# The shared expert's last product computed in the final PSUM sums

### What does this kernel compute?

```python
x = _layernorm(x + _L0_attn_ref(x, ...), axis=-1)
x = _layernorm(x + _L0_xattn_ref(x, ctx_1024, ctx_1024, ...), axis=-1)
x = _layernorm(x + _L0_ffn_ref(x, ...), axis=-1)

# _L0_ffn_ref: 4 of 32 experts for each token, weights topk_w summing to 2.5
gate_vals = silu(einsum('th,eih->tei', tokens, gate_w))
up_vals = einsum('th,eih->tei', tokens, up_w)
expert_out = einsum('tei,ehi->teh', gate_vals * up_vals, down_w)
sel = take_along_axis(expert_out, topk_idx[:, :, None], axis=1)
mixed = (sel * topk_w[:, :, None]).sum(1)
sg = silu(einsum('bsh,ih->bsi', hidden_states, shared_gate_w))
su = einsum('bsh,ih->bsi', hidden_states, shared_up_w)
shared = einsum('bsi,hi->bsh', sg * su, shared_down_w)
return mixed + shared
```

### Which lines change?

The shared expert's last product (`pe_shared_out`, `vec_acc`) leaves the first stage, and with it the pipeline's last step. The inner values `hs` are stored to DRAM instead of `base`, loaded back in the second stage, and multiplied with `w_shared_out` into the PSUM banks of the third stage: for the first eight groups ahead of the loads, for the others when their bank is free. TensorE then adds two of the four routed parts, and VectorE the other two. The token's own value is added to each of its four expert rows as they are evacuated, so that it counts four times; the routing weights, the shared expert's values and the norm's epsilon are scaled to match. The evacuation with this sum moves from ScalarE to VectorE, and the copy of an expert's gate and up weights from VectorE to ScalarE. Some PSUM banks of the setup get other numbers.

```diff
-        def pe_shared_out(e, i):
-            e.wait_ge(SEM["v_hs"], i + 1)
...
-            for t in range(T):
-                for k in range(DK):
-                    m = e.matmul(bank[0][:, t * D:(t + 1) * D], hs[:, k, t * P:(t + 1) * P], w_shared_out[:, k, :],
-                                 start=k == 0, stop=k == DK - 1)
-            m.then_inc(SEM["p_shout"], 1)
...
         def pe_pTb(e, i):
             e.wait_ge(SEM["a_shb"], i + 1)
+            after(e, SEM["a_q"], min(i + 1, nseq))
             after(e, SEM["a_vo"], min(i + 2, nseq))
-            after(e, SEM["v_acc"], i - 2)
...
         def pe_out(e):
-            def bases(g):
-                e.matmul(sum_rows(g), ident, base_rows(g), start=True, stop=False)
...
+            def shared(g):
+                j, n = OUTS[g]
+                for t in range(n):
+                    for k in range(DK):
+                        e.matmul(sum_rows(g)[:, t * D:(t + 1) * D],
+                                 hs_sb[:, (j + t) // T, k, (j + t) % T * P:(j + t) % T * P + P],
+                                 w_shared_out[:, k, :], start=t == 0 and k == 0, stop=False)
...
             for g in range(len(OUTS)):
+                if g >= 8:
+                    e.wait_ge(SEM["v_sum"], g - 7)
+                    shared(g)
                 e.wait_ge(SEM[f"ld_f{g % STEPS}"], 16 * (g // STEPS + 1))
-                after(e, SEM["v_sum"], g - 7)
-                for k in range(TOPK - 1):
-                    m = e.matmul(sum_rows(g), ident, part(g, k), start=k == 0 and g >= 8, stop=k == TOPK - 2)
+                for k in range(2):
+                    m = e.matmul(sum_rows(g), ident, part(g, k), start=False, stop=k == 1)
                 m.then_inc(SEM["p_sum"], 1)
...
             def sums(g):
-                if g >= 8:
-                    ch(e.tensor_tensor(part(g, 3), part(g, 3), base_rows(g), ALU.add))
+                ch(e.tensor_tensor(part(g, 3), part(g, 2), part(g, 3), ALU.add))
...
-        def act_yb(e, b, u):
+        def act_wgu(e, b, u, w):
             n = number(b, u)
-            e.wait_ge(SEM["p_down"], n + 1)
-            after(e, SEM[f"st_y{n % YS}"], 16 * (n // YS))
-            e.activation(yb[n % YS][:, :], bank[6 + u % 2][:, 0:D], ACT.Copy, scale=rowsb[n % ROWS][:, D:D + 1])\
-                .then_inc(SEM["a_yb"], 1)
+            after(e, SEM["p_gu"], n - WG + 1)
+            e.activation(wgu[u % WG][:, :], w_flat[:, bass.ds(w, DK * D)], ACT.Copy).then_inc(SEM["a_wgu"], 1)
...
             for n in range(BLOCKS):
...
                 if left > 2:
                     act_gb(e, b, u + 2)
-                act_yb(e, b, u)
+                if left > WG:
+                    act_wgu(e, b, u + WG, w.pop(n + WG))
...
-        def vec_wgu(e, b, u, w):
+        def vec_yb(e, b, u):
             n = number(b, u)
-            after(e, SEM["p_gu"], n - WG + 1)
-            e.tensor_copy(wgu[u % WG][:, :], w_flat[:, bass.ds(w, DK * D)]).then_inc(SEM["v_wgu"], 1)
+            e.wait_ge(SEM["p_down"], n + 1)
+            after(e, SEM[f"st_y{n % YS}"], 16 * (n // YS))
+            e.scalar_tensor_tensor(yb[n % YS][:, :], bank[6 + u % 2][:, 0:D], rowsb[n % ROWS][:, D:D + 1],
+                                   rowsb[n % ROWS][:, 0:D], ALU.mult, ALU.add).then_inc(SEM["v_yb"], 1)
...
             for n in range(BLOCKS):
...
                 if left > 1:
                     vec_hb(e, b, u + 1)
-                if left > WG:
-                    vec_wgu(e, b, u + WG, w.pop(n + WG))
+                vec_yb(e, b, u)
...
-        def vec_acc(e, i, ch):
...
-            for t in range(T):
-                m = e.scalar_tensor_tensor(acc_sb[:, t, :], bank[0][:, t * D:(t + 1) * D], 0.5, x2[i % 2][:, t, :],
-                                           ALU.mult, ALU.add)
...
-            def store_acc(e, i):
+            def store_hs(e, i):
+                e.wait_ge(SEM["v_hs"], i + 1)
+                e.dma_start(inner[:, i * DK * S:(i + 1) * DK * S], hs[:, :, :].rearrange("p k s -> p (k s)"))\
+                    .then_inc(SEM["st_hs"], 16)
```

More of the change, by code:

```diff
@@ L32 @@
     "a_gb", "a_hg", "a_k", "a_norm", "a_num", "a_pTa", "a_pTb", "a_pr", "a_prT", "a_q", "a_sc", "a_sha", "a_shb",
-    "a_tanh", "a_v", "a_vo", "a_x1", "a_x1T", "a_x2", "a_x2T", "a_xbT", "a_yb", "a_z", "g_frs", "g_iota", "g_pow1",
-    "g_pow2", "g_row", "g_rs1", "g_rs2", "g_xc", "g_xc2", "ld_base", "ld_cT", "ld_const", "ld_qk", "ld_vo", "ld_w",
+    "a_tanh", "a_v", "a_vo", "a_wgu", "a_x1", "a_x1T", "a_x2", "a_x2T", "a_xbT", "a_z", "g_frs", "g_iota", "g_pow1",
+    "g_pow2", "g_row", "g_rs1", "g_rs2", "g_xc", "g_xc2", "ld_cT", "ld_const", "ld_hs", "ld_qk", "ld_vo", "ld_w",
     "ld_we", "ld_x", "ld_xT", "p_av1", "p_av2", "p_den", "p_down", "p_gu", "p_k", "p_out2", "p_pTa", "p_pTb",
[L36 to L40, removed]
+    "p_prT", "p_q", "p_rank", "p_router", "p_s1", "p_s2", "p_setup", "p_sg", "p_spread", "p_su", "p_sum", "p_tab",
+    "p_v", "p_vo", "p_x1T", "p_x2T", "p_xbT", "p_z", "st_hs", "st_rowa", "st_rowb", "st_zrow", "v_adr", "v_bk",
+    "v_const", "v_fve", "v_h1", "v_hb", "v_hb1", "v_hs", "v_idx", "v_idx1", "v_key", "v_msel", "v_mx", "v_mxa",
+    "v_mxb", "v_nblk", "v_nmr", "v_o", "v_onehot", "v_own", "v_r", "v_rden", "v_rep", "v_route", "v_setup", "v_sha",
+    "v_shb", "v_sum", "v_tab", "v_ve1", "v_ve2", "v_yb", "v_zrow",
     *(f"{n}{u}" for n in ("ld_f", "st_out") for u in range(STEPS)),
@@ L87, in build @@
     y = nc.dram_tensor("y", (TOPK * N + BLOCKS * P, D), F32).ap()
-    base = nc.dram_tensor("base", (N, D), F32).ap()
+    inner = nc.dram_tensor("inner", (P, nseq * DK * S), F32).ap()
     ctx = ExitStack()
@@ L188, in build @@
         hs = sa("hs", [P, DK, S])
-        acc_sb = sa("acc_sb", [P, T, D])
         row = sa("row", [P, TOPK, T, RW])
@@ L227, in build @@
         yb = [sb(f"yb{u}", [P, D]) for u in range(YS)]
-        base_sb = sb("base_sb", [P, TILES, D])
+        hs_sb = sb("hs_sb", [P, nseq, DK, S])
         f4 = [w_flat[:, u * TOPK * FT * D:(u + 1) * TOPK * FT * D].rearrange("p (k t d) -> p k t d", k=TOPK, t=FT)
@@ L280, in pe_setup @@
                 for k in range(DK):
-                    e.matmul(bank[3][:, db * D:(db + 1) * D], w_attn[:, k, 0, db * P:(db + 1) * P],
+                    e.matmul(bank[2][:, db * D:(db + 1) * D], w_attn[:, k, 0, db * P:(db + 1) * P],
                              w_attn[:, k, 1, :], start=k == 0, stop=k == DK - 1)
@@ L285, in pe_setup @@
                     for k in range(DK):
-                        m = e.matmul(bank[4][:, 2 * j + db:2 * j + db + 1], w_attn[:, k, 1 - j, db * P:(db + 1) * P],
+                        m = e.matmul(bank[3][:, 2 * j + db:2 * j + db + 1], w_attn[:, k, 1 - j, db * P:(db + 1) * P],
                                      b_attn[:, k, j:j + 1], start=k == 0, stop=k == DK - 1)
@@ L290, in pe_setup @@
             for k in range(DK):
-                e.matmul(bank[6][:, 0:1], rep[:, k, 0, :], b_attn[:, k, 1:2], start=k == 0, stop=k == DK - 1)
+                e.matmul(bank[5][:, 0:1], rep[:, k, 0, :], b_attn[:, k, 1:2], start=k == 0, stop=k == DK - 1)
             e.wait_ge(SEM["ld_vo"], 16)
@@ L294, in pe_setup @@
                 for k in range(DK):
-                    m = e.matmul(bank[5][:, db * D:(db + 1) * D], w_attn[:, k, 2, db * P:(db + 1) * P],
+                    m = e.matmul(bank[4][:, db * D:(db + 1) * D], w_attn[:, k, 2, db * P:(db + 1) * P],
                                  w_attn[:, k, 3, :], start=k == 0, stop=k == DK - 1)
@@ L302, in pe_setup_out @@
                 for k in range(DK):
-                    e.matmul(bank[6][:, j * D:(j + 1) * D], rep[:, k, 1 + j, :], w[:, k, wi, :],
+                    e.matmul(bank[5][:, j * D:(j + 1) * D], rep[:, k, 1 + j, :], w[:, k, wi, :],
                              start=k == 0, stop=False)
-                m = e.matmul(bank[6][:, j * D:(j + 1) * D], c("ones", 1), bo_rows[:, j, :], start=False, stop=True)
+                m = e.matmul(bank[5][:, j * D:(j + 1) * D], c("ones", 1), bo_rows[:, j, :], start=False, stop=True)
             m.then_inc(SEM["p_setup"], 1)
@@ L557, in pe_tables @@
             e.wait_ge(SEM["v_key"], nseq)
-            e.wait_ge(SEM["v_acc"], nseq)
+            e.wait_ge(SEM["v_hs"], nseq)
             e.matmul(bank[7][0:E, 0:1], macc[:, 0, :], c("ones")[:, 0:1], start=True, stop=True)\
@@ L582, in pe_gu @@
             e.wait_ge(SEM["a_xbT"], n + 1)
-            e.wait_ge(SEM["v_wgu"], n + 1)
+            e.wait_ge(SEM["a_wgu"], n + 1)
             after(e, SEM["v_hb"], n - 3)
@@ L593, in pe_down @@
             e.wait_ge(SEM["v_hb"], n + 1)
-            after(e, SEM["a_yb"], n - 1)
+            after(e, SEM["v_yb"], n - 1)
             e.matmul(bank[6 + u % 2][:, 0:D], hb[u % 2][:, :], w_flat[:, bass.ds(w + 2 * D, D)],
@@ L606, in part @@
             return flat(f4[g % STEPS][:, k, 0:OUTS[g][1], :])
-        def base_rows(g):
-            j, n = OUTS[g]
-            return flat(base_sb[:, j:j + n, :])
         def sum_rows(g):
```

(89 more changed lines are left out.)

### Where does the old version spend its time?

One profiled execution on the slowest core, in us unless ns is written; L12 is line 12 of the kernel. 1 busy time (PEld: TensorE's weight loads), 2 busy tenths in 40 slices (PEclk: granted clock), 3 DMA queues, 4 the chain that ended last, 5 costly groups with the idle time before them and its releaser, 6 DMA issues.

```text
span 885.8 us, 24318 instructions
## 1 busy us (share of the span) xinstructions
PE 800.3 (90%) x8358; PEld 671.7 (76%) x8358; DVE 574.4 (65%) x2115; ACT 448.7 (51%) x1150; POOL 416.0 (47%) x501
## 2 busy tenths in 40 slices
PE   7778999999999999999998539899999998999885
PEld 5566888888888888888887428788888887887332
DVE  3235687788778787788788554455556655555376
ACT  1365656665666655665663104555555555555033
POOL 0210154546446454546436653455556665556123
PEclk9799999999999999999999768899999999999999
DMA  6661232334332432324222227655455544452896
GB/s 230 155 141 65 78 110 92 101 105 135 95 116 73 139 120 93 100 105 139 91 74 77 87 79 267 209 158 152 150 154 150 155 151 147 144 159 92 308 401 251
DMA packets 69657, 125.10 MB, mean 141 GB/s; under 512 B 9665, under 2 KB 43329, under 8 KB 69282
## 3 DMA queue, kind: packets, MB, share of 16 engines
q1 hardware_dynamic: 51394, 81.60, 30.6%
q0 software_dynamic: 13776, 37.77, 11.8%
q10 hardware_dynamic: 4368, 4.20, 1.4%
HBM read 73.16 MB, written 50.36 MB: 139 GB/s over the span
## 4 chain that ended last, share of the span: by engine, by line
PE 64%; DMA 9%; issue 9%; POOL 7%; SPq 4%; DVE 3%; ACT 3%; ACTq 0%; POOLq 0%; DVEq 0%; another core or an unknown queue 0%
PE banks L587 10%; PE banks L275 7%; DMA y<-yb_tile,idcol_tile 5%; PE banks L394 4%; SPq L621 4%; PE banks L595 3%; PE banks L382 3%; PE banks L315 3%; POOL y L1424 3%; PE banks L355 3%; PE banks L336 3%; PE banks L372 3%; PE banks L327 3%; PE banks L488 3%; PE banks L519 3%
## 5 line engine op out<-in xcount | busy, mean ns | idle before, releaser
L1424 POOL DMA_INDIRECT y<-yb_tile,idcol_tile x159 | 161.9, 1018 | 131.4 <-ACT yb_tile L940 95.8
L587 PE MATMUL banks<-xbT_tile,wgu_tile 128*128 128x128 f32 x1272 | 177.0, 283 | 19.9 <-ACT xbT_tile L778 19.7
L587 PEld LDWEIGHTS banks<-xbT_tile,wgu_tile 128*128 128x128 f32 x1272 | 157.5, 195 | 32.4 <-ACT xbT_tile L778 31.8
L1232 DVE SCALAR_TENSOR_TENSOR hb_tile<-gb_tile,banks 128x128 f32<-128x128 f32 x159 | 45.5, 286 | 113.9 <-ACT gb_tile L934 99.9
L1391 POOL DMA_INDIRECT routed<-row_tile,idx_tile x64 | 63.2, 988 | 88.5 <-PE banks L411 66.8
L934 ACT ACTIVATE gb_tile<-banks 128x128 f32<-128x128 f32 x159 | 44.7, 281 | 107.2 <-PE banks L587 75.8
L595 PE MATMUL banks<-w_expert_tile,hb_tile 128*128 x318 | 95.8, 384 | 0.3 <-DVE hb_tile L1236 0.3
L940 ACT ACTIVATE yb_tile<-banks,rowsb_tile 128x256 f32<-128x256 f32 x159 | 76.1, 479 | 20.7 <-DMA y<-yb_tile,idcol_tile 8.1
L1248 DVE COPY wgu_tile<-w_expert_tile 128x512 f32 x159 | 78.2, 493 | 1.3 <-issue 1.3
L778 ACT ACTIVATE xbT_tile<-banks 128x256 f32<-128x256 f32 x159 | 62.4, 392 | 32.6 <-PE banks L275 30.5
L1359 POOL TENSOR_TENSOR rs_tile<-ve_tile,half_neg_tile 128x2 f32<-128x2 f32 x16 | 11.5, 716 | 141.9 <-DVE ve_tile L1036 141.9
(11 more groups left out here) (203 smaller groups left out, 1804.6 us busy)
## 6 DMA issues: line engine op xcount, KB each, us to landing
rowsb_tile<-routed SPq DMA_DIRECT2D x159, 129.0 KB
w_expert_tile<-y SPq DMA_DIRECT2D x15, 1024.0 KB, 16.5
w_expert_tile<-w_expert SPq DMA_DIRECT2D x16, 768.0 KB, 6.1
cT_tile<-ctxT SPq DMA_DIRECT2D x16, 384.0 KB, 3.6
routed<-zrow_tile SPq DMA_DIRECT2D x1, 4128.0 KB, 25.3
xT_tile<-xT SPq DMA_DIRECT2D x16, 256.0 KB
x_sb_tile<-x SPq DMA_DIRECT2D x16, 256.0 KB
base<-acc_sb_tile SPq DMA_DIRECT2D x16, 256.0 KB
```

The costliest lines, as they stand in the source:

```text
L587: m = e.matmul(bank[2 + u % 4][:, h * P:(h + 1) * P], wgu[u % WG][:, k * D + h * EI:k * D + (h + 1) * EI], xbT[u % 2][:, k * P:(k + 1) * P ...
L1232: e.scalar_tensor_tensor(hb1[u % 2][:, :], gb[u % 2][:, :], 1.0, bank[2 + u % 4][:, 0:EI], ALU.add, ALU.mult).then_inc(SEM["v_hb1"], 1)
L1424: e.indirect_dma_start(y, bass.IndirectOffsetOnAxis(ap=idcol[n % ROWS][:, :], axis=0), yb[n % YS][:, :], None).then_inc(SEM[f"st_y{n % YS} ...
```

### How long did it take before?

| what | value |
|---|---|
| time, median of 3 runs | 888.98 us (888.9 to 889.41) |
| the profiled execution: own time / span | 887.8 us / 885.8 us |
| mean granted TensorE clock | 0.966 of full speed |
| TensorE matmul busy | 800.3 us (90%) |
| VectorE busy | 574.4 us (65%) |
| ScalarE busy | 448.7 us (51%) |
| GpSimd busy | 416.0 us (47%) |

### What did the forecast say?

The prediction took TensorE to bound the first stage, its waits for ScalarE's copies to slow the expert stage, and result loads to hold the end: 889 - 21 - 10 + 1 = 859 us, range 836 to 875.

### What happened to the run time?

The kernel now needs 7.0% more time.

The kernel after the change takes 950.9 us (median of 10 runs, 949.02 to 954.35), the kernel before 888.94 us in the same sessions. The ratio is 1.0703, with a 95% interval of 1.0677 to 1.0729: slower by 62 us. The profiled execution took 951.84 us, its span is 950.0 us, and its mean granted clock is 0.931 (before: 0.966).

The account below looks back on a forecast made before the run.

Parts of the forecast that it names:

- The first stage gets 21 us shorter: First stage: TensorE, busy 99.78 of 100 us, loses 1.89 us per sequence; about 25 us winnable, 21 us counted.
- The size of the saving: First stage: about 13 x 1.89 = 25 us, counted as 21 us because removing a filler may bare a TensorE wait.
- The expert stage gets 10 us shorter: Expert stage: a third of the 31.8 us that TensorE's weight loads wait for ScalarE's transposed rows goes, 10 us.
- The end costs 1 us more: End: loads of the results hold the chain; TensorE's swapped products and VectorE's extra sum mostly hidden, 1 us more.
- The strongest way to the other side: Expert stage: ScalarE's weight copy costs 0.2 us more for each of 159 blocks, 32 us; 896 us; slower overall 0.05.

### Why was the prediction wrong?

The main cause of the 62 us is where the new store stands in SyncE's program. The store of the shared expert's inner values of sequence t-3 waits in step t for values that VectorE finishes late in that step, and the loads of the next sequence stand behind it. In the old kernel the store in this place took sums that the step before had made. With the new store moved one step later, and all else of the change kept, the kernel took 876.6 us instead of 950.9; the old kernel with only this wait added took 968.2 us instead of 890.1.

The way from the late load to TensorE has a second link of the same kind. GpSimd's sum on the newly loaded tokens stood ahead of the factor for the second norm of an older sequence, so TensorE waited for tokens that had nothing to do with the load. With these two swapped on GpSimd, and the store left in its bad place, the kernel took 879.4 us.

The two links close a ring, and so the delay comes again in every step. The inner values that the store waits for are made from the tokens that TensorE transposes at the start of the step (L274), and these transposes wait, through the factor, for the load behind the store before. From one step's transposes to the next ones', in the kernel after, TensorE's products up to the last of L354 take 16.8 us (196.62 to 213.38), VectorE's work in its program up to the inner values 6.5 us (to the store at 219.90), the store and the late load 6.9 us (to 226.82), GpSimd's sum and factor 2.4 us (to 229.20), ScalarE's normalized tokens 1.2 us (to 230.35). That is 33.7 us, the length of a step; its ends on TensorE, from the chain:

```profile
196.62 1.12 PE banks L274 x4
...
211.56 1.82 PE banks L354 x8
...
230.35 1.12 PE banks L274 x4
```

What TensorE has left to do after 213.38 us ends 4.7 us before the ring has come round, and it waits. Moving the store cut the ring in one place and the swap on GpSimd in another, and a step took 27.25 and 27.4 us.

The Trainium skill, "TensorE: Matmul & The Clock Gate", section "Architectural detail: the array is 16× 32×32, not 1× 128×128", says that VectorE's and ScalarE's queues are strict FIFO (first in, first out) and GpSimd's too, per core of it. The trace agrees for GpSimd: its factor started 1.36 us after the late sum started at 226.82 us, though GpSimd had been idle for 7.64 us and VectorE had finished the factor's input at 192.48 us.

Point by point:

- **The first stage gets 21 us shorter, because TensorE is full there and loses 1.89 us a sequence.** This is the step that failed. The twelve full steps grew by 67.8 us. The premise held for the old kernel, where TensorE was busy 99.78 of 100 us; that a full engine stays full did not follow. The prediction summed the work that left TensorE and never asked what the new store waits for, though the diff shows that wait, nor what stands behind the store in SyncE's program. It looked for the danger in TensorE's own order alone.
- **The size of the saving.** With the store moved, the same steps take 27.25 us against 28.26: 1.0 us a step, not the 1.6 that the prediction counted (21 us over 13), and not the 1.89 of the products. In a step without a wait TensorE takes 26.77 us (209.62 to 236.39 in its chain) where the old kernel took 28.30 (208.95 to 237.25). Other products grew by 0.35 us there: the router's, which stood behind the one that is gone, from 0.81 to 0.97, transposes from 0.87 to 0.92 and from 1.31 to 1.45. The other 0.5 us are waits that come in some of the steps, as ahead of L354 in the next one:

```profile
248.46 0.29 issue
248.75 1.99 PE banks L354 x8
```

  The whole first stage, up to the first load of routed rows, was then 12.0 us shorter (518.29 us against 530.30). So the 21 us were too many even without the store's wait, and 876.6 us is still 18 us above the forecast.
- **The expert stage gets 10 us shorter, by a third of the waits for the transposed rows.** This failed too, in its mechanism. From 80 us after the start of that stage to 270 us, TensorE's weight loads waited 21.5 us for ScalarE's transposed rows in the old kernel. With the change and the store moved the profile puts 7.0 us down to them and gives no releaser for another 14.8 us. These are the waits of that stretch (waited for: us, times, longest us), the old kernel in the first fence, the one with the store moved in the second:

```profile
PEld banks L587 <- ACT xbT_tile L778: 21.5, 36, 2.0
```

```profile
PEld banks L574 <- issue: 14.8, 27, 0.6
...
PEld banks L574 <- ACT xbT_tile L763: 7.0, 8, 2.0
```

  The waits without a name are the same wait: in the timeline each of them ends 0.04 to 0.06 us after ScalarE has finished a copy of transposed rows, as the named ones do in both kernels. One of them:

```profile
641.92 0.38 ACT L763 ACTIVATE xbT_tile<-banks 128x256 f32<-128x256 f32 x1
...
642.35 0.97 PEld L574 LDWEIGHTS banks<-xbT_tile,wgu_tile 128*128 128x128 f32 x8 [0.56 <-issue]
```

  So the wait for the rows stayed, 21.8 us against 21.5. The evacuation that ScalarE gave up had little waiting to give: in this stretch of the old kernel ScalarE waited 6.3 us for it in all:

```profile
ACT yb_tile L940 <- issue: 4.1, 26, 0.2
ACT yb_tile L940 <- PE banks L595: 2.2, 12, 0.5
```

  The stage took 292.3 us in the old kernel, 288.0 with the change as it is, and 294.2 with the store moved, in one execution each: no gain that can be told from zero. What would shorten the wait was not tried.
- **The end costs 1 us more.** Right in size: 63.2 us before, 63.7 after in one execution each, with the loads of the results still on the chain.
- **The strongest way to the other side was ScalarE's weight copy, to 896 us.** Wrong: the copy rose from 493 to 626 ns, but the expert stage did not grow. The way that came about was not among those thought of.

### What carries over to other kernels?

When a transfer is moved to an earlier point of the pipeline, ask of the queue that issues it: is what it waits for ready when its turn comes, and what is due behind it? A full engine says what a stage costs only as long as its inputs keep coming, so read the order of the queue that feeds it before its busy time is counted as won. If work that needs a late input stands on an in-order engine ahead of work that doesn't, putting it behind can be as good as making the input early: here 879.4 us against 876.6. Where such links close a ring from one step to the next, the sum of the ring sets the length of a step: here 33.7 us, of which TensorE was busy 29.05.

### What did the runs show of the hardware?

A wait of TensorE is paid twice. In the kernel after, TensorE waits 14.3 us in the three steps between 200 and 300 us, 4.8 us a step, for the normalized tokens, and the product that follows then takes 3.41 us where it takes 1.73 us with the store moved. The wait, and then the product from the chain, first in the kernel after, then in the other:

```profile
PE banks L274 <- ACT x_tile L889: 14.3, 3, 4.9
```

```profile
231.47 3.41 PE banks L314 x8
```

```profile
263.64 1.73 PE banks L314 x8
```

That is the ratio of the two clock levels, 1.2 and 2.4 GHz, and the granted clock of the stretch from 200 to 300 us is 0.91 against 1.00. Waiting and slow products together, 4.8 + 1.7 us, make nearly all of the 6.7 us by which a step of the kernel after is longer than one with the store moved (33.9 against 27.25). The Trainium skill, "TensorE: Matmul & The Clock Gate", section "What's actually happening", says that a gate sets this clock by how busy TensorE has been; the trace agrees, since the slow products stand right behind the waits.
